# A fused graph-convolution and attention kernel: the steep branch of the leaky ReLU as one VectorE operation per group, and hW evacuated by VectorE with its bias row added there

## Chip, cores and metric

One core of a Trainium2 chip runs the kernel. The time is the device time of one execution in microseconds (us). Three runs of the kernel before were made, and their median is what the prediction is held against.

## What is computed

There are 64 graphs of 128 nodes with 128 features, and an integer adjacency matrix for each. Cut to what matters (D = 128):

```python
h = maximum(layernorm(x), 0)
x = x + relu(relational_conv(h, adj))       # here: only relation 1 occurs, the loop weights
h = maximum(layernorm(x), 0)
hW = h @ W_w.T + W_b
q, k = hW @ Q_w.T + Q_b, hW @ K_w.T + K_b
e = q @ k.T / sqrt(D)
e = where(e >= 0, e, 0.2 * e)               # the leaky ReLU
e = where(adj == 0, -1e9, e)
x = x + relu(softmax(e) @ hW)
```

## The kernel before, in words

The graphs go in 16 groups of PER = 4, so that a tile of a group is 128 partitions x 512 columns. Every engine runs its own program, slot by slot (`slots`, L102); in slot c it does the work of several neighbouring groups, each at another stage. Most slots run in a loop of four slots each; the first and the last are written out. Semaphores alone tie the engines together. There is no planner: each engine's order is the order of the calls in its slot function, and a waiting instruction holds all behind it on its engine.

- VectorE (`vector_slot`, L568), in slot c: `scores_to_logits` of group c-2, `second_norm` of c-1 (four L476), `gated_values` of c (L523, writes vals), `first_norm_stats` of c+2 (L466, L471), `residual` of c (L533, waits for agg), `invert_sums` of c-2 (L549), `second_norm_stats` of c (L466, L471), `first_norm` of c+2 (four L476).
- TensorE (`tensor_slot`, L688), in slot c: turn the second norm of c-1, turn p of c-2, `relational_sum` of c (L638, waits for vals), `v_product` (L648), `hw_product` (L658, L660) and `scores_product` (L671, L673) of c-1, `gates_products` of c+1 (L604, L606), turn the first norm of c+2, `weighted_sum` of c-2 (L685).
- ScalarE (`scalar_slot`, L437), in slot c: relu of the first norm (c+1) and the second (c-1), `attention` of c-3, `v_to_sbuf` of c-1 (L388), `count_plain` of c-1, `hw_to_sbuf` of c-1 (L407), `pT_to_sbuf` of c-2, `exponentials` of c-1 (L425), `gate_tanh` of c+1 (L435). The exponentials there work on the logits that VectorE makes in its next slot, and the tanh behind them is what `gated_values` of that slot waits for.
- GpSimd (`pool_slot`, L335): the mask of c (L303), the one-hot of c+1 (L313), the inverse deviations (L329, L332) of both norms, and the last addition of c-3 (L322).
- SyncE issues loads and stores, none of which the change touches.

The places that the change touches:

- `scores_to_logits` (L497). The scores of a group lie in the PSUM bank b_e. For each of its four graphs one tensor_scalar (L508) writes steep = max(-0.8 * e, column), with the 129th column of hW as a value per partition, and one fused add-and-minimum (L513) writes the logits and their row minimum, with a read of the accumulator behind it. The two kinds alternate: steep 0, steep 1, logits 0, steep 2, logits 1, and so on. Every logits operation signals, and ScalarE starts the exponential of a graph at its signal.
- `hw_product` (L650) writes the group's hW (4 x 129 columns) into the two banks b_hg. The bias row comes in by two bf16 matmuls (L658): `spread` is filled with 1/32, and `parts` holds the row split into three bf16 parts of 32 partitions each. `gates_products` writes its own result into the same banks and so waits (L601) until hW is evacuated.
- `hw_to_sbuf` (L400) is the evacuation, by ScalarE.
- Ahead of the slots the bias rows are split: `rows`, `rest`, `high`, `middle`, `parts`, 385 columns wide, by VectorE for 384 of them (L815 to L826) and by ScalarE for the last (L790 to L803). TensorE waits for the latter (L884) before its first slot.

## Time and profile before

| what | us |
|---|---|
| runs | 174.83, 175.57, 176.66 |
| median | 175.57 |
| span of the profiled execution | 172.4 |
| TensorE busy in it | 150.0 (87%) |
| VectorE busy in it | 137.7 (80%) |
| ScalarE busy in it | 113.5 (66%) |
| GpSimd busy in it | 109.3 (63%) |

The profile gives one execution, from its first to its last instruction; that span is the only time recorded for it, and the median of the runs lies 3.2 us above it (174.83 to 176.66 is 2.4 to 4.3 above). The mean granted clock of TensorE in it is 0.984 of full speed.

### The profile page before, as it was taken

The page shows a single profiled execution, that of the slowest core. Times are in us where ns is not written, and L with a number is a line of the kernel's source. Part 1 is how long each engine was busy: PE and PEld are TensorE (multiplying, and loading weights), DVE is VectorE, ACT ScalarE, POOL GpSimd, SP SyncE. Part 2 cuts the span into 40 slices and gives each one's busy share as a digit, 9 for nine tenths or more (in the row PEclk, how much of TensorE's full clock was granted, in tenths as well). Part 3 has the DMA queues.
Part 4 walks back from the last instruction along what each step waited for, and adds up shares of the span by engine and source line. Part 5 has one row for each costly group of instructions (what it writes and reads, how often), then busy time and mean ns, then how long its engine had stood idle before and what let it go on. Part 6 is the DMA issues. An engine that isn't in the chain of part 4 may idle for free.

```text
span 172.4 us, 3973 instructions
## 1 busy us (share of the span) xinstructions
PE 150.0 (87%) x988; PEld 122.9 (71%) x988; DVE 137.7 (80%) x639; ACT 113.5 (66%) x339; POOL 109.3 (63%) x122
## 2 busy tenths in 40 slices
PE   6777969799999999999999999999999999969500
PEld 2346758587878788888888887889797988746400
DVE  0697899999999999999999999999999676664210
ACT  3124367487877778786868686869696968587700
POOL 3339687474778878787878787878787854530200
PEclk9999999999999999999999999999999999999985
DMA  3990204040303323232415141505050202040040
GB/s 96 255 258 0 63 4 122 0 123 1 116 11 92 93 85 103 75 110 59 123 41 144 50 133 32 151 24 159 23 159 0 61 0 61 0 124 1 0 122 13
DMA packets 26961, 13.29 MB, mean 77 GB/s; under 512 B 1344, under 2 KB 26944, under 8 KB 26944
## 3 DMA queue, kind: packets, MB, share of 16 engines
q1 hardware_dynamic: 26512, 12.92, 26.3%
q10 hardware_dynamic: 432, 0.20, 0.4%
q8 instruction: 5, 0.08, 0.2%
q14 instruction: 12, 0.10, 0.2%
HBM read 8.91 MB, written 4.19 MB: 76 GB/s over the span
## 4 chain that ended last, share of the span: by engine, by line
PE 39%; DVE 35%; issue 13%; POOL 3%; DMA 3%; ACT 2%; DVEq 0%; ACTq 0%; SPq 0%; POOLq 0%
DVE pool_of_tiles L476 14%; PE b_agg L638 9%; PE b_h L586 6%; DVE bn L466 6%; PE b_pT L586 4%; DVE steep L508 4%; PE b_e L673 4%; PE b_v L648 4%; PE b_hg L660 4%; DVE logits L513 3%; PE b_hg L606 3%; DMA pool_of_tiles<-in_x 3%; POOL rstd L332 3%; DVE mv L471 2%; DVE neg_max L513 2%
## 5 line engine op out<-in xcount | busy, mean ns | idle before, releaser
L476 DVE TENSOR_SCALAR pool_of_tiles<-pool_of_tiles,mv,rstd 128x128 f32<-128x128 f32 x128 | 42.7, 445 | 2.9 <-POOL rstd L332 2.8
L332 POOL TENSOR_TENSOR rstd<-var_eps,minus_half 128x4 f32<-128x4 f32 x32 | 33.3, 1041 | 2.7
L425 ACT ACTIVATE p<-logits,neg_max 128x128 f32<-128x128 f32 x64 | 25.4, 397 | 12.7 <-DVE neg_max L513 12.7
L329 POOL TENSOR_SCALAR var_eps<-mv 128x4 f32<-128x4 f32 x32 | 8.2, 256 | 39.6 <-DVE mv L471 39.6
L606 PE MATMUL b_hg<-w_hg,pool_of_tiles 128*128 128x256 f32 x128 | 32.8, 379 | 0.0
L466 DVE BATCH_NORM_STATS2 bn<-pool_of_tiles 128x6 f32<-128x128 f32 x128 | 27.8, 278 | 5.9 <-DMA pool_of_tiles<-in_x 5.8
L606 PEld LDWEIGHTS b_hg<-w_hg,pool_of_tiles 128*128 128x128 f32 x128 | 24.3, 190 | 4.4
L322 POOL TENSOR_TENSOR pool_of_tiles<-att,pool_of_tiles 128x512 f32<-128x512 f32 x15 | 19.0, 1269 | 10.0 <-ACT att L375 10.0
L313 POOL TENSOR_SCALAR onehot<-adj 128x512 f32<-128x512 int32 x16 | 23.8, 1490 | 1.3
L303 POOL TENSOR_SCALAR masked<-adj 128x512 bf16<-128x512 int32 x16 | 24.1, 1509 | 0.0
L508 DVE TENSOR_SCALAR steep<-b_e,hW 128x128 f32<-128x128 f32 x64 | 20.8, 346 | 3.9 <-PE b_e L673 3.4
L660 PEld LDWEIGHTS b_hg<-w_hw,pool_of_tiles 128*128 128x128 f32 x128 | 16.8, 191 | 5.5 <-issue 5.3
L660 PE MATMUL b_hg<-w_hw,pool_of_tiles 128*128 128x129 f32 x128 | 18.6, 275 | 0.0
L375 ACT ACTIVATE att<-b_pv,rinv 128x128 f32<-128x128 f32 x60 | 17.0, 373 | 1.2 <-PE b_pv L685 1.2
L513 DVE CUSTOM_DVE_ANT_0 logits<-b_e,steep 128x128 f32<-128x128 f32 x64 | 17.8, 285 | 0.0
L388 ACT ACTIVATE vT<-b_v,v_bias 128x512 f32<-128x512 f32 x16 | 11.0, 687 | 10.0 <-PE b_v L648 10.0
L673 PEld LDWEIGHTS b_e<-pool_of_tiles,vT 128*128 128x128 f32 x128 | 16.8, 192 | 0.6
L638 PE MATMUL b_agg<-vals,onehot 128*128 128x128 f32 x128 | 17.1, 277 | 0.0
L648 PE MATMUL b_v<-pool_of_tiles,w_v 128*128 128x512 f32 x32 | 16.5, 597 | 0.7 <-ACT pool_of_tiles L361 0.7
L673 PE MATMUL b_e<-pool_of_tiles,vT 128*128 128x128 f32 x128 | 16.9, 275 | 0.0
L685 PE MATMUL b_pv<-hW,pT 128*128 128x128 f32 x120 | 15.9, 276 | 0.2 <-ACT pT L415 0.2
L638 PEld LDWEIGHTS b_agg<-vals,onehot 128*128 128x128 f32 x128 | 15.5, 192 | 0.3 <-DVE vals L523 0.2
(102 smaller groups left out, 257.9 us busy)
## 6 DMA issues: line engine op xcount, KB each, us to landing
pool_of_tiles<-in_x SPq DMA_DIRECT2D x16, 256.0 KB, 3.5
adj<-in_adj SPq DMA_DIRECT2D x16, 256.0 KB, 2.9
out<-pool_of_tiles SPq DMA_DIRECT2D x15, 256.0 KB, 3.0
out<-pool_of_tiles SPq DMA_DIRECT2D x2, 128.0 KB, 2.3
rows<-in_L_gnn_b_loop ACTq DMA_DIRECT2D x1, 64.0 KB, 3.3
rows<-in_L_gnn_bg_loop ACTq DMA_DIRECT2D x1, 64.0 KB, 3.8
W_loop<-in_L_gnn_W_loop SPq DMA_DIRECT2D x1, 64.0 KB, 3.8
rows<-in_L_gnn_W_b ACTq DMA_DIRECT2D x1, 64.0 KB, 4.6
```

The lines of the kernel that those rows point to most:

```text
L303: pool.tensor_scalar(masked[r][:, :], adj[g % RING][:, :], 0.0, None, ALU.is_equal)\
L313: pool.tensor_scalar(onehot[r][:, :], adj[g % RING][:, :], 1.0, None, ALU.is_equal)\
L332: pool.tensor_tensor(rstd[k][:, :], var_eps[k][:, :], minus_half[:, :], ALU.pow)\
L425: ins = nc.scalar.activation(graph(p[r], b), graph(logits[r], b), ACT.Exp, bias=neg_max[r][:, b:b + 1], scale=-1.0, accum_out=p_sum[r][:, ...
L466: ins = nc.vector.bn_stats(bn[k][:, b, :], graph(tile, b))
L476: ins = nc.vector.tensor_scalar(graph(tile_out, b), graph(tile, b), mv[k][:, b, 0:1], rstd[k][:, b:b + 1], ALU.subtract, ALU.mult)
L508: nc.vector.tensor_scalar(graph(steep, b), graph(b_e, b), SLOPE - 1.0, hW[r][:, b, D:D + 1], ALU.mult, ALU.max).then_inc(S["steep"], 1)
L513: nc.vector.tensor_tensor_reduce(graph(logits[r], b - 1), graph(b_e, b - 1), graph(steep, b - 1), -1.0, 3.0e38, ALU.add, ALU.min, neg_max[ ...
L606: ins = nc.tensor.matmul(hg_view[:, b, :], graph(h0T[r], b), w_hg[:, :], start=False, stop=b % 2 == 1)
L638: ins = nc.tensor.matmul(graph(b_agg, b), graph(onehot[r], b), graph(vals[r], b), start=True, stop=True)
L660: ins = nc.tensor.matmul(hg_view[:, b, 0:D + 1], graph(h1T[r], b), w_hw[:, :], start=False, stop=b % 2 == 1)
L673: ins = nc.tensor.matmul(graph(b_e, b), graph(vT[r], b), graph(h1T[r], b), start=False, stop=b == PER - 1)
```

## The change

The steep branch becomes one scalar_tensor_tensor of 128x512 for the group, with the column of hW broadcast along each graph's 128 columns; one wait for it follows, and then the four logits operations. The evacuation of hW moves from ScalarE to VectorE, behind `second_norm_stats` and ahead of `first_norm`, as one tensor_tensor of 128x516 that adds the bias row, broadcast over the four graphs, from `rows`. The two bias matmuls of `hw_product` go, and each of its four products starts its own accumulation; a wait for the evacuation of the group before is added there. ScalarE's evacuation no longer stands in its slot. The split of the bias rows shrinks to 256 columns, and ScalarE's seven small operations ahead of the slots go; TensorE's wait there is for 3 instead of 7. The fallback program for other relations, which does not run here, uses the same functions.

```diff
@@ -184,10 +184,10 @@
         w_v = sb("w_v", [128, 128])
         v_bias = sb("v_bias", [128, 1])
         rows = sb("rows", [128, 3 * D + 1])
-        rest = sb("rest", [128, 3 * D + 1])
-        high = sb("high", [128, 3 * D + 1], BF16)
-        middle = sb("middle", [128, 3 * D + 1], BF16)
-        parts = sb("parts", [128, 3 * D + 1], BF16)
+        rest = sb("rest", [128, 2 * D])
+        high = sb("high", [128, 2 * D], BF16)
+        middle = sb("middle", [128, 2 * D], BF16)
+        parts = sb("parts", [128, 2 * D], BF16)
         over = sb("over", [128, GROUPS])
         over_row = sb("over_row", [128, 1])
         flag = sb("flag", [1, 1], I32)
@@ -397,15 +397,6 @@
                 nc.scalar.activation(counted_out[:, :], adj[g % RING][:, :], ACT.Square, bias=minus_half[:, 0:1],
                                      accum_out=at).then_inc(S["counted"], 1)
 
-        def hw_to_sbuf(act, S, j, g):
-
-            if has(j, g):
-                r = g % 2
-                act.wait_ge(S["hw"], lin(j, g, plus=1))
-                wait(act, S, "pv", lin(j, g, plus=-1))
-                wait(act, S, "logits", lin(j, g, PER, -PER))
-                nc.scalar.activation(hW[r][:, :, :], hg_view[:, :, 0:D + 1], ACT.Copy).then_inc(S["hwS"], 1)
-
         def pT_to_sbuf(act, S, j, g):
 
             if has(j, g):
@@ -440,7 +431,6 @@
                 relu_second(act, S, j, c - 1)
                 exponentials(act, S, j, c - 2)
                 v_to_sbuf(act, S, j, c - 1)
-                hw_to_sbuf(act, S, j, c - 1)
                 pT_to_sbuf(act, S, j, c - 2)
                 count_plain(act, S, j, c - 1)
                 exponentials(act, S, j, c - 1)
@@ -454,7 +444,6 @@
             attention(act, S, j, c - 3)
             v_to_sbuf(act, S, j, c - 1)
             count_plain(act, S, j, c - 1)
-            hw_to_sbuf(act, S, j, c - 1)
             pT_to_sbuf(act, S, j, c - 2)
             if not ends(j, c, 0):
                 exponentials(act, S, j, c - 1)
@@ -501,18 +490,24 @@
                 wait(dve, S, "p", lin(j, g, plus=-1))
                 dve.wait_ge(S["hwS"], lin(j, g, plus=1))
                 wait(dve, S, "scores", lin(j, g, plus=1))
-                for b in range(PER + 1):
-                    if b < PER:
-
-
-                        nc.vector.tensor_scalar(graph(steep, b), graph(b_e, b), SLOPE - 1.0, hW[r][:, b, D:D + 1],
-                                                ALU.mult, ALU.max).then_inc(S["steep"], 1)
-                    if b >= 1:
-                        dve.wait_ge(S["steep"], lin(j, g, PER, b))
-                        apart(dve, j, passed)
-                        nc.vector.tensor_tensor_reduce(graph(logits[r], b - 1), graph(b_e, b - 1), graph(steep, b - 1),
-                                                       -1.0, 3.0e38, ALU.add, ALU.min,
-                                                       neg_max[r][:, b - 1:b]).then_inc(S["logits"], 1)
+                nc.vector.scalar_tensor_tensor(by_graph(steep), by_graph(b_e), SLOPE - 1.0,
+                                               hW[r][:, :, D:D + 1].to_broadcast([128, PER, D]), ALU.mult, ALU.max)\
+                    .then_inc(S["steep"], 1)
+                dve.wait_ge(S["steep"], lin(j, g, plus=1))
+                apart(dve, j, passed)
+                for b in range(PER):
+                    nc.vector.tensor_tensor_reduce(graph(logits[r], b), graph(b_e, b), graph(steep, b), -1.0, 3.0e38,
+                                                   ALU.add, ALU.min, neg_max[r][:, b:b + 1]).then_inc(S["logits"], 1)
+
+        def hw_to_sbuf(dve, S, j, g):
+
+            if has(j, g):
+                r = g % 2
+                dve.wait_ge(S["hw"], lin(j, g, plus=1))
+                wait(dve, S, "pv", lin(j, g, plus=-1))
+                nc.vector.tensor_tensor(hW[r][:, :, :], hg_view[:, :, 0:D + 1],
+                                        rows[:, 2 * D:3 * D + 1].unsqueeze(1).to_broadcast([128, PER, D + 1]), ALU.add)\
+                    .then_inc(S["hwS"], 1)
 
         def gated_values(dve, S, j, g):
 
@@ -577,6 +572,7 @@
             residual(dve, S, j, c, extra)
             invert_sums(dve, S, j, c - 2)
             second_norm_stats(dve, S, j, c)
+            hw_to_sbuf(dve, S, j, c - 1)
             first_norm(dve, S, j, c + 2)
             if ends(j, c, 2):
                 add_last_attention(dve, S)
@@ -653,12 +649,9 @@
                 r = g % 2
 
                 pe.wait_ge(S["vals"], lin(j, g, plus=2) if not isinstance(j, int) else min(g + 2, GROUPS))
+                wait(pe, S, "hwS", lin(j, g))
                 for b in range(PER):
-                    if b % 2 == 0:
-                        nc.tensor.matmul(hg_view[:, b:b + 2, 0:D + 1], spread[:, :], twice(parts[:, 2 * D:3 * D + 1]),
-                                         start=True, stop=False)
-                    ins = nc.tensor.matmul(hg_view[:, b, 0:D + 1], graph(h1T[r], b), w_hw[:, :], start=False,
-                                           stop=b % 2 == 1)
+                    ins = nc.tensor.matmul(hg_view[:, b, 0:D + 1], graph(h1T[r], b), w_hw[:, :], start=True, stop=True)
                 ins.then_inc(S["hw"], 1)
 
         def scores_product(pe, S, j, g):
@@ -787,20 +780,6 @@
                                      scale=SCALE * (1.0 - SLOPE)).then_inc(scores_folded, 1)
                 gate_tanh(act, main, 0, 1)
 
-                s = slice(3 * D, 3 * D + 1)
-                act.wait_ge(scores_folded, 3)
-                nc.scalar.activation(high[:, s], rows[:, s], ACT.Copy).then_inc(scores_folded, 1)
-                act.wait_ge(scores_folded, 4)
-                nc.scalar.activation(rest[:, s], high[:, s], ACT.Identity, bias=rows[:, s], scale=-1.0)\
-                    .then_inc(scores_folded, 1)
-                act.wait_ge(scores_folded, 5)
-                nc.scalar.activation(middle[:, s], rest[:, s], ACT.Copy).then_inc(scores_folded, 1)
-                act.wait_ge(constants, CONSTANTS)
-                act.wait_ge(scores_folded, 6)
-                nc.scalar.activation(parts[0:32, s], high[0:32, s], ACT.Copy)
-                nc.scalar.activation(parts[32:64, s], middle[32:64, s], ACT.Copy)
-                nc.scalar.activation(parts[64:96, s], middle[64:96, s], ACT.Identity, bias=rest[64:96, s],
-                                     scale=-1.0).then_inc(scores_folded, 1)
                 slots(act, lambda j, c: scalar_slot(act, main, j, c), -3, 1, first=1)
 
             @block.vector
@@ -808,7 +787,7 @@
                 start_counts(dve, main, "rinv", "logits")
                 first_norm_stats(dve, main, 0, 0)
 
-                s = slice(0, 3 * D)
+                s = slice(0, 2 * D)
                 dve.wait_ge(rows_in, 48)
                 nc.vector.tensor_scalar(rows[:, 0:D], rows[:, 0:D], 0.5, None, ALU.mult).then_inc(folded, 1)
                 dve.wait_ge(folded, 1)
@@ -881,7 +860,7 @@
 
                 gates_products(pe, main, 0, 1)
                 turn_first_norm(pe, main, 0, 2)
-                pe.wait_ge(scores_folded, 7)
+                pe.wait_ge(scores_folded, 3)
                 slots(pe, lambda j, c: tensor_slot(pe, main, j, c), -2, 2, first=1)
                 pe.wait_ge(flagged, 2)
                 pe.wait_ge(main["x1"], GROUPS)
```

## Rows read from the trace of the kernel before

**Rows 1.** The page, part 1: busy time, share of the span, instructions.
```profile
PE 150.0 (87%) x988; PEld 122.9 (71%) x988; DVE 137.7 (80%) x639; ACT 113.5 (66%) x339; POOL 109.3 (63%) x122
```

**Rows 2.** Busy time by window, two of seven slots: length, then each engine.
```profile
82.91:91.64 8.73, 8.56 (x62) 7.35 (x61) 8.21 (x41) 6.78 (x21) 6.84 (x8) 1.00 0.30 85
...
118.82:127.33 8.51, 8.51 (x60) 7.34 (x60) 8.04 (x40) 6.77 (x21) 6.73 (x8) 1.00 0.29 88
```

**Rows 3.** Timeline, VectorE, one slot: start us, us, engine, line.
```profile
80.49 0.61 DVE L508 TENSOR_SCALAR steep<-b_e,hW 128x128 f32<-128x128 f32 x2
...
81.03 0.29 DVE L513 CUSTOM_DVE_ANT_0 logits<-b_e,steep 128x128 f32<-128x128 f32 x1
...
81.98 0.28 DVE L513 CUSTOM_DVE_ANT_0 logits<-b_e,steep 128x128 f32<-128x128 f32 x1
...
82.25 0.29 DVE L513 CUSTOM_DVE_ANT_0 logits<-b_e,steep 128x128 f32<-128x128 f32 x1
...
82.47 1.48 DVE L476 TENSOR_SCALAR pool_of_tiles<-pool_of_tiles,mv,rstd 128x128 f32<-128x128 f32 x4
...
83.87 0.67 DVE L523 SCALAR_TENSOR_TENSOR vals<-th,b_hg 128x512 f32<-128x512 f32 x1
...
86.03 0.69 DVE L533 SCALAR_TENSOR_TENSOR pool_of_tiles<-b_agg,pool_of_tiles 128x512 f32<-128x512 f32 x1 [0.18 <-PE b_agg L638]
...
86.64 0.17 DVE L549 RECIPROCAL rinv<-p_sum 128x4 f32<-128x4 f32 x1
...
87.78 0.38 DVE L471 BATCH_NORM_AGGREGATE mv<-bn 128x2 f32<-128x6 f32 x4 [0.15 <-DVE bn L466]
...
88.08 1.09 DVE L476 TENSOR_SCALAR pool_of_tiles<-pool_of_tiles,mv,rstd 128x128 f32<-128x128 f32 x4
...
89.22 0.61 DVE L508 TENSOR_SCALAR steep<-b_e,hW 128x128 f32<-128x128 f32 x2
```

**Rows 4.** Timeline, the other engines in the same slot.
```profile
81.37 0.40 ACT L425 ACTIVATE p<-logits,neg_max 128x128 f32<-128x128 f32 x1 [0.84 <-DVE neg_max L513]
...
82.29 1.51 POOL L303 TENSOR_SCALAR masked<-adj 128x512 bf16<-128x512 int32 x1
...
82.71 0.39 ACT L425 ACTIVATE p<-logits,neg_max 128x128 f32<-128x128 f32 x1
...
83.09 0.57 ACT L435 ACTIVATE th<-b_hg 128x512 f32<-128x512 f32 x1
...
84.01 0.66 PE L586 MATMUL b_h<-ident,pool_of_tiles 128*128 128x128 f32 x4 [0.17 <-DVE pool_of_tiles L476]
...
87.25 0.28 PE L658 MATMUL b_hg<-parts,spread 128*128 128x258 bf16 x1
...
87.36 0.61 PE L660 MATMUL b_hg<-w_hw,pool_of_tiles 128*128 128x129 f32 x4
...
88.19 0.59 ACT L407 ACTIVATE hW<-b_hg 128x516 f32<-128x516 f32 x1
...
88.92 0.38 PE L604 MATMUL b_hg<-parts,spread 128*128 128x512 bf16 x1
```

**Rows 5.** Groups of instructions by line, VectorE.
```profile
L817 DVE TENSOR_TENSOR rest<-rows,high 128x384 f32<-128x384 f32 x1 | 0.6, 558 | 0.0
```

**Rows 6.** Chain of waits, turns of the second norm (one per slot).
```profile
31.35 0.66 PE b_h L586 x4
...
110.26 0.66 PE b_h L586 x4
...
135.84 0.62 PE b_h L586 x4
```

**Rows 7.** Timeline, the head.
```profile
10.85 0.55 DVE L825 TENSOR_TENSOR parts<-rest,middle 32x384 bf16<-32x384 f32 x1
...
22.83 0.42 PEld L586 LDWEIGHTS b_h<-ident,pool_of_tiles 128*128 128x128 f32 x4 [1.72 <-ACT parts L802]
```

**Rows 8.** Timeline, the tail.
```profile
157.08 0.61 DVE L508 TENSOR_SCALAR steep<-b_e,hW 128x128 f32<-128x128 f32 x2 [2.23 <-PE b_e L673]
```

## The prediction

> **What bounds the kernel now.** I read the busy shares first, then the busy time slot by slot, then one slot in the timeline, then the chain of waits. The reader should see in the shares that TensorE (87%) and VectorE (80%) are both near full, while ScalarE has a third of its time free [rows 1]. A slot in the middle lasts 8.73 us. In a late one (8.51 us) TensorE is busy for all 8.51 [rows 2]. Seven slots were read so: four of 8.72 to 8.80 us, then three of 8.51 to 8.56, each with 8.5 us of TensorE.
>
> The timeline says who sets the 8.73. From one steep branch to the next (80.49 to 89.22) VectorE goes from operation to operation with three idle moments: 0.18 us ahead of the residual, where it waits for agg, and twice 0.15 us between the batch-norm statistics and their aggregation [rows 3]. TensorE meanwhile waits 0.17 us for VectorE's second norm [rows 4]. So the slot is a loop: second norm on VectorE, turns and agg on TensorE, residual and all the rest on VectorE, with VectorE nearly full in it. TensorE alone would need 8.51. Whatever VectorE gains or loses in the loop moves the slot, down to TensorE's floor. The second norm is turned at 31.35 in slot 2, at 110.26 in slot 11 and at 135.84 in slot 14 [rows 6]: nine intervals of 8.77 on average, then three of 8.53.
>
> **The evacuation of hW, added to VectorE.** No row shows a tensor_tensor of 128x516 from PSUM. The nearest is the residual, 128x512 from PSUM and SBUF: 0.69 us long, and the next operation starts 0.61 us after it began [rows 3]. The only wide tensor_tensor before, 128x384 in SBUF, took 558 ns [rows 5], which lies on the same line (128 columns fewer, 0.13 us less). I take +0.61 us a slot. It stands between the aggregation (87.78) and `first_norm` (88.08). Its input, hW in PSUM, is complete at 87.36 + 0.61 = 87.97 [rows 4], and 0.22 us sooner without the two bias matmuls, as each holds TensorE's queue for 0.11 us (87.25 to 87.36) [rows 4]. So it does not wait, and nothing hides it: behind it in VectorE's queue stand `first_norm` and the whole of the next slot. Bounds: 0.59 us, what ScalarE needs for the same elements [rows 4], and 0.69 us, if it overlaps with no neighbour; over 13 slots that is 0.3 us less or 1.0 us more.
>
> **The steep branch, taken out of VectorE.** Four steep operations start 0.27 us apart (80.49, then 81.03 for the first logits behind two of them), and steep with logits takes 82.47 - 80.49 = 1.98 us [rows 3]. The one operation should last 0.69 us and free the engine after 0.60, like the residual. By that VectorE saves 4 x 0.27 - 0.60 = 0.48 us. But it gives some back: the first logits operation now waits until all 512 columns are written. Such a wait for an operation just ahead costs 0.15 us of idle time in these loops (statistics to aggregation) [rows 3]. Before, this was covered by the next steep. So the logits start at 0.69 + 0.15 = 0.84 us, where they started at 0.54. Four of them at 0.22 (82.25 to 82.47) to 0.27 us (81.98 to 82.25) end at 1.7 to 1.9 us, where they ended at 1.98.
>
> **What takes most of that back: the tanh.** ScalarE starts the first exponential 0.34 us after the first logits began (81.03 to 81.37). Four exponentials and then the tanh follow; when nothing holds them they start 0.38 to 0.39 apart (82.71, 83.09), and the tanh lasts 0.57 [rows 4]. Counted from the first steep, the tanh would end at 0.84 + 0.34 + 4 x 0.39 + 0.57 = 3.31, and vals, which needs it, starts at 3.35. Before, vals started at 83.87 - 80.49 = 3.38 [rows 3]. VectorE itself would be ready at 1.7 to 1.9 + 1.40 (second norm) = 3.1 to 3.3. So it stands still until the tanh is done, and only 0.03 us is left of the saving at this point. The next gain is the wait for agg: from vals to the residual there were 2.16 us, 0.18 of it idle. TensorE gets the second norm earlier, at 3.1 to 3.3, and needs 2.16 us more from there to the end of agg (83.87 to 86.03), so agg is ready at 5.2 to 5.5. VectorE's own work ends at 3.35 + 1.98 = 5.33. I take 5.33, where it was 5.54: 0.21 us saved in all. From residual to steep there were 89.22 - 86.03 = 3.19 us; with hW 3.80. The new slot is 5.33 + 3.80 = 9.13 us, +0.40.
>
> **TensorE.** The bias matmuls give 0.22 us a slot. `gates_products` now needs hW out of the banks: VectorE starts at 88.08 and ends at 88.77, so gates could start near 88.8, and it started at 88.92 [rows 4]. The floor would be 8.51 - 0.22 = 8.29, far under 9.13, so neither the saving nor this wait counts in the loop. The added wait for the group before in `hw_product` asks for an evacuation made a slot earlier, so it costs nothing. ScalarE loses 0.48 us a slot (0.59 busy), but it waits 0.84 us for VectorE ahead of the exponentials anyway [rows 4]: nothing.
>
> **Head and tail.** VectorE's split narrows by 128 columns. Of that, the three operations on its path, the last 0.55 us long [rows 7], give some 0.13 + 2 x 0.03 = 0.2 us. ScalarE's seven small operations held TensorE for 1.72 us until 22.83 [rows 7], but the second norm that TensorE turns there is ready only then, too: nothing. In slot 14 and in the tail the scores are on the path, because VectorE waits there for b_e, 2.23 us in the tail [rows 8]; each gets 0.22 us from the bias matmuls. The tail gives 0.1 of it back, since the exponentials start 0.3 us later but then run 0.39 apart. Together -0.2 - 0.2 - 0.1 = -0.5 us.
>
> **The sum.** Ten intervals (1 to 10, held by VectorE) x 0.40 = +4.0. Three (11 to 13), held by TensorE at 8.51, rise to 9.13: 3 x 0.62 = +1.9. Edges -0.5. In all +5.4 us on a span of 172.4, which becomes 177.8. The span lies 3.2 us under the median of the runs, and what lies around it (launch and end) is untouched, so 175.57 + 5.4 = 181.0 us.
>
> **Rivals.**
> 1. The tanh and the wait inside the branch don't bind, and the whole 0.48 us stays: +0.13 us a slot, 10 x 0.13 + 3 x 0.35 - 0.5 = +1.9 us, 177.4 us. For it: ScalarE has slack in total. Against it: rows 4 show the exponentials and the tanh as a chain hung on the first logits. 14%.
> 2. Faster, through TensorE's floor. Beside the 0.48 us, the wait for agg (0.18) goes, and the second norm gets off GpSimd's mask operation: its four operations take 1.40 us beside it, where `first_norm`'s take 1.09 [rows 3], and the mask (82.29) starts 0.18 us ahead of it [rows 4]. Then the slot is 8.73 + 0.61 - 0.48 - 0.18 - 0.31 = 8.37: 10 x -0.36 + 3 x -0.14 - 0.5 = -4.5 us, 171.1 us. It decides where the tanh ends before 2.6 us behind the first steep; the rows give 3.31. 4%.
> 3. Slower, through GpSimd's mask. hW delays VectorE by 0.61 us against GpSimd, whose work hangs on the statistics ahead of it. The mask, 1.51 us long, would then run from 1.19 to 2.70 us behind the first steep. The second norm would start at 1.7, inside it; if it were held to the mask's end it would finish at 2.70 + 1.09 = 3.79, agg at 5.95, and the slot would be 9.75: 10 x 1.02 + 3 x 1.24 - 0.5 = +13.4 us, 189.0 us. Against it: before, the second norm began 0.18 us into the mask and had all but finished when the mask ended at 83.80 [rows 3, 4]. 5%. (The Trainium skill states this as a rule, SBUF — State Buffer, section Who interferes with whom: of a VectorE operation in a two-port mode and a GpSimd operation, the one that issues second blocks until the first is done. By that rule the time is rival 3's. The trace does not agree, as four second-norm operations run under one mask.)
>
> The forecast's own case has 70%: 178.9 us if the 0.15 us wait is nothing (13 x 0.15 less), 182.9 if the logits keep 0.27 us and agg ends at 5.48. The rest, 7%, is a slack or a stall that I don't see, half to each side.
>
> **Range and chances.** The unknown costs at their ends: all of the 0.48 us kept gives 177.4; nothing saved gives 10 x 0.61 + 3 x 0.83 - 0.5 = +8.1, so 183.7. I take this as the range. A measurement of this kernel tells about 1% (1.8 us) from no change. Faster by over 1% is rival 2, 4%. Within 1% (up to 177.3) is half of rival 1 and a little of the rest, 9%. Slower has 87%.
>
> **What would show it.** Right: slots near 9.1 us throughout, also the late ones; a hW operation of 0.69 us on VectorE ahead of `first_norm`; one steep of 0.69 us and the first logits 0.84 us behind its start; vals released by the tanh, not by VectorE; TensorE with some 0.8 us idle a slot. The steps fail if the logits follow steep at once, if vals starts well before 3.3 us, or if the second norm's four operations leave 1.1 to 1.4 us. The forecast is wrong if the middle slots stay under 8.9 us.

## The result and the profile after

| | before | changed |
|---|---|---|
| median of four runs, us | 175.74 (174.83 to 176.66) | 180.57 (179.54 to 181.34) |
| ratio, 95% interval | | 1.028 (1.022 to 1.034) |
| span of the profiled execution, us | 172.4 | 179.6 |

The change costs 4.8 us. (The four runs of before are the three of the prediction's median and one more, 175.90.) Ratios and intervals, here and below, compare only the executions within 1.5% of the fastest of their kernel; the medians take in all. The spans differ by 7.2 us, and that is not the change alone: around the changed kernel's span lie 1.7 us (181.34 - 179.6), so if as much lies around the other, that execution took some 174.1 us, less than any run listed. The profiled execution of the changed kernel was the slowest of its four. So the two traces have to be compared stretch by stretch.

The page, busy shares and the two rows of the slices that tell most:

```profile
PE 152.2 (85%) x944; PEld 123.4 (69%) x956; DVE 138.0 (77%) x607; ACT 100.8 (56%) x317; POOL 109.4 (61%) x122
...
PEclk9958988999999999999999999999999999999965
```

VectorE is busy for as long as before (138.0 against 137.7 us, [rows 1]): what hW adds, the merge takes off. Only ScalarE got emptier, by 12.7 us. So the busy sums alone would say that nothing was lost. PEclk has two dips near the start, the 5 and 8 of the third and fourth slice and the two 8s behind the next 9; in both the clock fell to half of full speed (0.50 from 10 to 14 us and from 26 to 28 us).

The timeline of the changed kernel over one slot, VectorE with the rows that release it, GpSimd's mask, and TensorE's turn of the second norm:

```profile
85.26 0.68 DVE L493 SCALAR_TENSOR_TENSOR steep<-b_e,hW 128x512 f32<-128x512 f32 x1
...
86.14 0.29 DVE L499 CUSTOM_DVE_ANT_0 logits<-b_e,steep 128x128 f32<-128x128 f32 x1 [0.19 <-DVE steep L493]
...
86.47 0.40 ACT L416 ACTIVATE p<-logits,neg_max 128x128 f32<-128x128 f32 x1 [2.12 <-DVE neg_max L499]
...
86.50 1.54 POOL L303 TENSOR_SCALAR masked<-adj 128x512 bf16<-128x512 int32 x1
...
86.99 1.21 DVE L465 TENSOR_SCALAR pool_of_tiles<-pool_of_tiles,mv,rstd 128x128 f32<-128x128 f32 x4
...
88.03 0.57 ACT L426 ACTIVATE th<-b_hg 128x512 f32<-128x512 f32 x1
...
88.25 0.66 PE L582 MATMUL b_h<-ident,pool_of_tiles 128*128 128x128 f32 x4
...
88.64 0.69 DVE L518 SCALAR_TENSOR_TENSOR vals<-th,b_hg 128x512 f32<-128x512 f32 x1 [0.44 <-ACT th L426]
...
90.57 0.69 DVE L528 SCALAR_TENSOR_TENSOR pool_of_tiles<-b_agg,pool_of_tiles 128x512 f32<-128x512 f32 x1
...
92.62 0.66 DVE L508 TENSOR_TENSOR hW<-b_hg,rows 128x516 f32<-128x516 f32 x1
...
93.19 1.13 DVE L465 TENSOR_SCALAR pool_of_tiles<-pool_of_tiles,mv,rstd 128x128 f32<-128x128 f32 x4
...
94.22 0.68 DVE L493 SCALAR_TENSOR_TENSOR steep<-b_e,hW 128x512 f32<-128x512 f32 x1
```

Read it as in [rows 3]. The first logits start 0.88 us behind steep (0.54 before), the exponentials and the tanh follow on ScalarE, and vals starts at 88.64, after 0.44 us of idle time, as the tanh ends at 88.60. That is 3.38 us behind steep, exactly as before. The residual comes 1.93 us later, without a wait (before 2.16, 0.18 of it idle), and from there to the next steep go 3.65 us (3.19 before). The slot is 8.96 us, where it was 8.73.

TensorE's turns of the second norm, slots 2, 11, 14, 15 and 16, in the changed kernel:

```profile
34.59 0.65 PE L582 MATMUL b_h<-ident,pool_of_tiles 128*128 128x128 f32 x4 [1.24 <-DVE pool_of_tiles L465]
...
115.11 0.66 PE L582 MATMUL b_h<-ident,pool_of_tiles 128*128 128x128 f32 x4
...
141.89 0.66 PE L582 MATMUL b_h<-ident,pool_of_tiles 128*128 128x128 f32 x4
150.51 0.66 PE L582 MATMUL b_h<-ident,pool_of_tiles 128*128 128x128 f32 x4 [0.36 <-DVE pool_of_tiles L465]
159.14 0.66 PE L582 MATMUL b_h<-ident,pool_of_tiles 128*128 128x128 f32 x4 [2.66 <-DVE pool_of_tiles L465]
```

Nine intervals of 8.95 us (8.77 in [rows 6]) and three of 8.93 (8.53): together 107.3 us against 104.5, so the loop gives +2.8. The interval from slot 14 to 15 gives +0.3 (8.62 against 8.35), and that from 15 to 16 +1.0 (8.63 against 7.62, the turns of before standing at 135.84, 144.19 and 151.81). The last one is new, and TensorE's 2.66 us of idle time marks it. The rest of the 7.2 us lies in the head (+1.6: the first load landed 1.2 us later) and in slot 1 (+1.6, beside the second dip of the clock). Of the 4.8 us between the medians, then, 4.1 are placed (2.8 + 0.3 + 1.0); the rest is not, and a dip of the clock in some executions can make it. Among the fourteen profiled executions of this document the dip in slot 1 stands in four of the eight with hW on VectorE (that slot took 10.0 to 10.4 us there, 8.4 to 8.5 in all others) and in none of the six with hW on ScalarE. That is too few to say that the change brings it.

Where the 1.0 us comes from is seen on VectorE and GpSimd in the timeline of the tail, first the kernel before, then the changed one:

```profile
149.64 1.27 POOL L322 TENSOR_TENSOR pool_of_tiles<-att,pool_of_tiles 128x512 f32<-128x512 f32 x1
149.70 2.06 DVE L476 TENSOR_SCALAR pool_of_tiles<-pool_of_tiles,mv,rstd 128x128 f32<-128x128 f32 x4 [1.47 <-POOL rstd L332]
...
151.91 1.27 POOL L322 TENSOR_TENSOR pool_of_tiles<-att,pool_of_tiles 128x512 f32<-128x512 f32 x1 [1.01 <-ACT att L375]
```

```profile
155.95 1.26 POOL L322 TENSOR_TENSOR pool_of_tiles<-att,pool_of_tiles 128x512 f32<-128x512 f32 x1
156.01 3.07 DVE L465 TENSOR_SCALAR pool_of_tiles<-pool_of_tiles,mv,rstd 128x128 f32<-128x128 f32 x4 [0.89 <-POOL rstd L332]
156.52 1.14 ACT L375 ACTIVATE att<-b_pv,rinv 128x128 f32<-128x128 f32 x4 [1.25 <-PE b_pv L678]
157.74 1.26 POOL L322 TENSOR_TENSOR pool_of_tiles<-att,pool_of_tiles 128x512 f32<-128x512 f32 x1 [0.53 <-ACT att L375]
```

The same four operations took 2.06 us before and 3.07 now. By duration (shortest, middle, longest in ns), from the view of one line, again first the kernel before, then the changed one:

```profile
L476 DVE TENSOR_SCALAR pool_of_tiles<-pool_of_tiles,mv,rstd x4: 333/334/1285, 149.7 to 151.4; 128x128 f32<-128x128 f32 x4
```

```profile
L465 DVE TENSOR_SCALAR pool_of_tiles<-pool_of_tiles,mv,rstd x4: 332/808/1353, 156.0 to 157.7; 128x128 f32<-128x128 f32 x4
```

An operation that takes 0.33 us took 1.28 beside GpSimd's first addition, in both kernels. In the changed one the last of the four, issued at 157.73, took 1.35 us beside the second addition. Before, the second addition began at 151.91, when the norm was over. Now it comes 0.5 us sooner against the norm. ScalarE's pT stands right behind its evacuation of hW before (148.85, 0.85 us ahead of the norm) and at 154.69, 1.32 us ahead of the norm, without it, and TensorE's product and att follow. The norm itself is not moved: it waits for GpSimd's rstd in both kernels and starts 1.84 to 1.85 us behind the aggregation, with hW on VectorE fitting into that wait.

### The profile page after: what moved, and what is told of

Same layout as the page of the kernel before. It is cut to its first block, busy times and chain, and to the rows that moved or that the text cites. A ratio compares the mean times of both kernels' runs of the same rounds, so it can differ in the third digit from the quotient of the medians.

```text
span 179.6 us, 3768 instructions
## 1 busy us (share of the span) xinstructions
PE 152.2 (85%) x944; PEld 123.4 (69%) x956; DVE 138.0 (77%) x607; ACT 100.8 (56%) x317; POOL 109.4 (61%) x122
## 4 chain that ended last, share of the span: by engine, by line
DVE 41%; PE 18%; issue 18%; ACT 11%; DMA 3%; POOL 2%; DVEq 1%; ACTq 1%; SPq 0%; POOLq 0%
DVE bn L455 12%; DVE pool_of_tiles L465 11%; ACT p L416 7%; DVE steep L493 5%; DVE mv L460 4%; PE b_agg L634 3%; DVE hW L508 3%; ACT th L426 3%; DMA pool_of_tiles<-in_x 3%; PE b_v L644 3%; DVE logits L499 2%; PE b_hg L602 2%; PE b_hg L654 2%; POOL rstd L332 2%; PE b_h L582 2%
## 5 line engine op out<-in xcount | busy, mean ns | idle before, releaser
L465 DVE TENSOR_SCALAR pool_of_tiles<-pool_of_tiles,mv,rstd 128x128 f32<-128x128 f32 x128 | 41.5, 428 | 2.9 <-POOL rstd L332 2.9
L416 ACT ACTIVATE p<-logits,neg_max 128x128 f32<-128x128 f32 x64 | 24.9, 390 | 30.4 <-DVE neg_max L499 30.4
L329 POOL TENSOR_SCALAR var_eps<-mv 128x4 f32<-128x4 f32 x32 | 7.5, 233 | 45.4 <-DVE mv L460 45.4
L303 POOL TENSOR_SCALAR masked<-adj 128x512 bf16<-128x512 int32 x16 | 24.8, 1549 | 0.4 <-PE b_e L666 0.4
L634 PE MATMUL b_agg<-vals,onehot 128*128 128x128 f32 x128 | 19.2, 295 | 0.6 <-DVE vals L518 0.4
L634 PEld LDWEIGHTS b_agg<-vals,onehot 128*128 128x128 f32 x128 | 16.2, 198 | 3.7 <-DVE vals L518 3.6
L644 PE MATMUL b_v<-pool_of_tiles,w_v 128*128 128x512 f32 x32 | 17.4, 626 | 0.7 <-ACT pool_of_tiles L361 0.7
L654 PE MATMUL b_hg<-w_hw,pool_of_tiles 128*128 128x129 f32 x128 | 17.0, 275 | 0.0
L582 PE MATMUL b_h<-ident,pool_of_tiles 128*128 128x128 f32 x64 | 10.5, 286 | 7.6 <-DVE pool_of_tiles L465 6.6
L499 DVE CUSTOM_DVE_ANT_0 logits<-b_e,steep 128x128 f32<-128x128 f32 x64 | 14.8, 287 | 2.5 <-DVE steep L493 2.3
```

What stands on the lines that cost most here:

```text
L303: pool.tensor_scalar(masked[r][:, :], adj[g % RING][:, :], 0.0, None, ALU.is_equal)\
L416: ins = nc.scalar.activation(graph(p[r], b), graph(logits[r], b), ACT.Exp, bias=neg_max[r][:, b:b + 1], scale=-1.0, accum_out=p_sum[r][:, ...
L465: ins = nc.vector.tensor_scalar(graph(tile_out, b), graph(tile, b), mv[k][:, b, 0:1], rstd[k][:, b:b + 1], ALU.subtract, ALU.mult)
L634: ins = nc.tensor.matmul(graph(b_agg, b), graph(onehot[r], b), graph(vals[r], b), start=True, stop=True)
L644: nc.tensor.matmul(b_v[:, :], w_v[:, :], h1T[r][:, :], start=True, stop=True).then_inc(S["v"], 1)
L654: ins = nc.tensor.matmul(hg_view[:, b, 0:D + 1], graph(h1T[r], b), w_hw[:, :], start=True, stop=True)
```

## Experiments

Each kernel ran beside the kernel before, whose median was 176.1, 175.9 and 176.2 us in the three sets. The mean slot below is that of the twelve intervals between slots 2 and 14 in the profiled execution (before 8.71, changed 8.94).

**The steep branch alone.** The kernel before, with the changed `scores_to_logits` and nothing else:

```diff
-                        nc.vector.tensor_scalar(graph(steep, b), graph(b_e, b), SLOPE - 1.0, hW[r][:, b, D:D + 1],
-                                                ALU.mult, ALU.max).then_inc(S["steep"], 1)
...
+                nc.vector.scalar_tensor_tensor(by_graph(steep), by_graph(b_e), SLOPE - 1.0,
+                                               hW[r][:, :, D:D + 1].to_broadcast([128, PER, D]), ALU.mult, ALU.max)\
+                    .then_inc(S["steep"], 1)
+                dve.wait_ge(S["steep"], lin(j, g, plus=1))
```

> The kernel before with the steep branch as one operation alone; hW stays with ScalarE. Theory (the tanh takes the saving back): vals starts 3.3 to 3.4 us behind the start of steep, released by the tanh, and the slot falls only because the wait for agg (0.18 us) goes and the second norm ends earlier, to TensorE's 8.5 us; 13 intervals, about 2 us less than before: 173.7. Rival (the whole 0.48 us is kept by VectorE): vals starts 2.9 to 3.1 us behind steep without a wait. Rival (one wide operation gains nothing at all): 175.6 and slots of 8.73.

Measured: 175.91 us, ratio 0.999 (0.994 to 1.004), mean slot 8.70: nothing, as the last rival had it. None of the three gave the reason. Its timeline:

```profile
99.76 0.69 DVE L504 SCALAR_TENSOR_TENSOR steep<-b_e,hW 128x512 f32<-128x512 f32 x1
...
100.43 1.27 POOL L322 TENSOR_TENSOR pool_of_tiles<-att,pool_of_tiles 128x512 f32<-128x512 f32 x1
...
101.49 1.79 DVE L476 TENSOR_SCALAR pool_of_tiles<-pool_of_tiles,mv,rstd 128x128 f32<-128x128 f32 x4
...
101.67 1.54 POOL L303 TENSOR_SCALAR masked<-adj 128x512 bf16<-128x512 int32 x1
...
102.54 0.57 ACT L435 ACTIVATE th<-b_hg 128x512 f32<-128x512 f32 x1
...
103.14 0.69 DVE L519 SCALAR_TENSOR_TENSOR vals<-th,b_hg 128x512 f32<-128x512 f32 x1
...
103.42 0.65 PE L582 MATMUL b_h<-ident,pool_of_tiles 128*128 128x128 f32 x4 [0.21 <-DVE pool_of_tiles L476]
```

The logits are done 1.73 us behind steep, 0.25 sooner than before, and the second norm starts 0.25 us sooner. But it ends no sooner: its four operations take 1.79 us where they took 1.48 [rows 3]. Taken one by one they are 0.35, 0.64, 0.33 and 0.72 us long. The first, which starts while GpSimd's addition still runs (to 101.70), has the length of an undisturbed one. The second and the fourth are held, and they end 0.72 and 1.62 us behind the start of GpSimd's mask. In the kernel before, the held ones end 0.70 and 1.59 us behind it (82.99 and 83.88, the mask starting at 82.29). In three of the six slots of this run between 66 and 111 us it is so; in the other three the first operation starts just 0.08 or 0.09 us ahead of the mask and ends 0.69 us behind the mask's start. In all six the norm is over only behind the mask.

So the mask sets when the second norm is done: TensorE's turn of it starts 1.75 us behind the mask's start here (103.42) and 1.72 before (84.01). The mask in turn stands behind GpSimd's addition and rstd, and starts 3.24 us behind VectorE's aggregation in both kernels (98.43 to 101.67, and 87.78 to 91.02). The merge shortens nothing on that path. The tanh ends at 103.11 and vals follows at once, 3.38 us behind steep as before. It isn't what holds agg: vals is complete at 103.83, and agg starts only at 104.35, behind the two turns.

**hW alone.** The changed kernel with the four separate steep operations, which is the diff above the other way round.

> The changed kernel with the four separate steep operations back; hW and its bias row stay with VectorE. Theory: hW costs 0.57 to 0.61 us a slot with nothing to cover it, vals is no longer held by the tanh, and the slot is 9.2 to 9.3 us: 2 to 4 us above the changed kernel, 183.5. Rival (the merge of steep brings nothing once hW is on VectorE, since the tanh sets vals anyway): slots of 8.95, 180.6.

Measured: 185.65 us, ratio 1.062 (1.055 to 1.068), mean slot 9.29, which is 0.58 us over the kernel before's. Nothing covers hW: from residual to steep 0.46 us are added, 0.57 for hW less 0.11 in `first_norm`. Against the changed kernel it is 0.35 us a slot and 5 us in all, more than the theory's 2 to 4. So beside hW the merge is worth 0.35 us a slot, though alone it is worth nothing. The timeline:

```profile
86.44 1.54 POOL L303 TENSOR_SCALAR masked<-adj 128x512 bf16<-128x512 int32 x1
...
87.17 1.57 DVE L465 TENSOR_SCALAR pool_of_tiles<-pool_of_tiles,mv,rstd 128x128 f32<-128x128 f32 x4
...
88.06 1.49 POOL L313 TENSOR_SCALAR onehot<-adj 128x512 f32<-128x512 int32 x1
...
88.80 0.65 PE L586 MATMUL b_h<-ident,pool_of_tiles 128*128 128x128 f32 x4 [0.74 <-DVE pool_of_tiles L465]
```

With hW on VectorE the norm comes later against GpSimd. Here it starts 0.73 us behind the mask and is caught by the one-hot as well: its third operation is 0.70 us long, and the turn starts 3.60 us behind steep (85.20). In the changed kernel the merge lets it start 0.49 us behind the mask; only its third operation is long (0.62 us), all four are over 0.15 us behind the mask, and the turn starts 2.99 us behind steep.

**The bias matmuls kept.** The changed kernel, with the bias row added on TensorE again, the split of the rows at 385 columns as before, and a plain copy on VectorE:

```diff
-                nc.vector.tensor_tensor(hW[r][:, :, :], hg_view[:, :, 0:D + 1],
-                                        rows[:, 2 * D:3 * D + 1].unsqueeze(1).to_broadcast([128, PER, D + 1]), ALU.add)\
+                nc.vector.tensor_copy(hW[r][:, :, :], hg_view[:, :, 0:D + 1])\
                     .then_inc(S["hwS"], 1)
...
+                    if b % 2 == 0:
+                        nc.tensor.matmul(hg_view[:, b:b + 2, 0:D + 1], spread[:, :], twice(parts[:, 2 * D:3 * D + 1]),
+                                         start=True, stop=False)
```

> The changed kernel with the bias matmuls kept on TensorE, the split at 385 columns, and hW evacuated by VectorE as a plain copy. Theory: TensorE's 0.22 us a slot is covered in the loop, so the slots stay at 8.9 to 9.0 us and the time within 1 us of the changed kernel's 180.6. Rival (with the bias matmuls gone TensorE falls idle more often and its clock drops near slot 1, which is where the time is lost): mean granted clock back to 0.98 or more and 1.5 to 2 us faster, 178.8.

Measured: 180.40 us, ratio 1.029 (1.023 to 1.035), mean slot 8.95, and a mean clock of 0.959 to 0.970 in its four executions (0.950 to 0.969 for the changed kernel). The two matmuls and the addition in the evacuation are worth nothing that this shows, and the rival's clock of 0.98 did not come back with them. The kernel before also ran at 0.952 to 0.985 in its many executions here.

**Steep in halves.** The changed kernel, two operations of 128x256, with the wait for each ahead of its two logits operations:

```diff
+                for h in range(2):
+                    two_graphs = slice(2 * h, 2 * h + 2)
+                    nc.vector.scalar_tensor_tensor(by_graph(steep)[:, two_graphs, :], by_graph(b_e)[:, two_graphs, :],
...
                 for b in range(PER):
+                    if b % 2 == 0:
+                        dve.wait_ge(S["steep"], lin(j, g, 2, b // 2 + 1))
+                        apart(dve, j, passed)
```

> The changed kernel with steep in two operations of 128x256. Theory: the first logits start at 0.55 to 0.6 us behind steep where they started at 0.88, so the tanh ends 0.25 to 0.3 us earlier and vals starts 3.1 us behind steep; slots of 8.7 to 8.75 us, 3 us less: 177.5. Rival (VectorE's count of operations sets the slot): 0.1 us more a slot for the further operation, 181.8.

Measured: the slots in the middle are 8.73 us (mean 8.79), as the theory said. The time does not show it cleanly: the median of ten is 179.69, two executions at a mean clock of 0.979 took 175.6 and 176.0 us, one at 0.973 took 177.7, and the seven at 0.943 to 0.965 took 179.5 to 181.0. The ratio, 1.005 (0.999 to 1.011), rests on the first three. The profiled execution (179.6) is one of the seven and has the clock at half speed both in slot 1, which took 10.0 us, and in the tail. So only the slot speaks for the theory: the further operation costs less than the earlier first logits bring.

**The tanh ahead of the fourth exponential.** The changed kernel, `gate_tanh` called from inside `exponentials`:

```diff
                 for b in range(PER):
+                    if b == PER - 1 and ahead_of_last is not None:
+                        ahead_of_last()
                     wait(act, S, "logits", lin(j, g, PER, b + 1))
...
-                exponentials(act, S, j, c - 1)
-            gate_tanh(act, S, j, c + 1)
+                exponentials(act, S, j, c - 1, lambda: gate_tanh(act, S, j, c + 1))
```

> The changed kernel with ScalarE's tanh issued ahead of the fourth exponential instead of behind it. In the changed kernel's slot vals waits 0.44 us for the tanh, but TensorE's two turns behind the second norm end only 0.05 us before agg may start. Theory (the tanh holds the slot): vals starts 0.4 us earlier and the slot falls to 8.5 to 8.6 us, 5 us less: 176. Rival (the second norm and its turn on TensorE hold agg just as late): vals starts earlier, but agg and the slot move by less than 0.1 us, 180.0 to 180.6.

Measured: 177.66 us, ratio 1.013 (1.006 to 1.021), mean slot 8.68. The timeline:

```profile
92.67 1.21 DVE L468 TENSOR_SCALAR pool_of_tiles<-pool_of_tiles,mv,rstd 128x128 f32<-128x128 f32 x4
...
93.32 0.58 ACT L428 ACTIVATE th<-b_hg 128x512 f32<-128x512 f32 x1
93.80 0.39 ACT L418 ACTIVATE p<-logits,neg_max 128x128 f32<-128x128 f32 x1
...
93.93 0.69 DVE L521 SCALAR_TENSOR_TENSOR vals<-th,b_hg 128x512 f32<-128x512 f32 x1
```

vals now starts 2.99 us behind steep (90.94), without a wait, and the slot falls by 0.26 us: less than the theory's 0.4, far more than the rival's 0.1. The tanh did hold the slot. Once it is away the second norm does: its turn starts 2.99 us behind steep as before, again behind the end of the mask, and agg starts right behind the two turns.

**The tail's additions behind the second norm.** The changed kernel:

```diff
+                if isinstance(j, int) and g in (GROUPS - 4, GROUPS - 3):
+                    pool.wait_ge(S["xn1"], GROUPS)
                 wait(pool, S, "att", lin(j, g, plus=1))
```

> The changed kernel with GpSimd's additions of groups 12 and 13 waiting for the second norm of group 15. Theory (an addition of GpSimd that reads SBUF and starts first holds VectorE's two-port second norm to its end): the four operations take 1.1 us instead of 3.07, and the kernel is 1.5 to 2 us faster, 178.8. Rival (the second norm is slow there for another reason, such as its own reads of rstd just written): no change, 180.6.

Measured: 176.12 us, ratio 1.000 (0.996 to 1.004); the expected 1.5 to 2 us became 4.4. In its timeline the norm is undisturbed:

```profile
153.60 1.11 DVE L467 TENSOR_SCALAR pool_of_tiles<-pool_of_tiles,mv,rstd 128x128 f32<-128x128 f32 x4 [0.89 <-POOL rstd L334]
...
154.79 2.50 POOL L324 TENSOR_TENSOR pool_of_tiles<-att,pool_of_tiles 128x512 f32<-128x512 f32 x2 [1.23 <-DVE pool_of_tiles L467]
```

The mean slot is unchanged (8.93), and the interval from slot 15 to 16 fell from 8.63 to 6.67 us. So 2.0 us are direct, and the rival is out. For the other 2.4 see the repeat below.

**GpSimd's addition a slot later.** Behind the one-hot, beside vals and the statistics; once with the merged steep, once in the kernel before as it is:

```diff
             one_hot(pool, S, j, c + 1)
+            if not is_last(j, c - 4):
+                add_attention(pool, S, j, c - 4)
             inverse_deviation(pool, S, j, c + 2, 0)
             inverse_deviation(pool, S, j, c, 1)
-            if not is_last(j, c - 3):
-                add_attention(pool, S, j, c - 3)
...
-            slots(pool, lambda j, c: pool_slot(pool, S, j, c), -3, 2)
+            slots(pool, lambda j, c: pool_slot(pool, S, j, c), -4, 2)
```

> The kernel before with the steep branch as one operation (as in the first experiment), and GpSimd's addition a slot later, behind the one-hot and so beside vals and the statistics. There, the second norm's first operation stood until the addition ended, and the four took 1.65 us where they took 1.40. Theory (the addition takes the merge's saving): the second norm takes 1.1 to 1.3 us, and the slot falls from 8.77 to TensorE's 8.5: 2 to 2.5 us less than before, 173.7. Rival (the tanh, which ended at the same moment, holds the slot alone): slots of 8.7 and over, 175.5 or more.

> The kernel before with nothing but GpSimd's addition a slot later, behind the one-hot: the control of the run with both. In the kernel before the addition ends 0.14 us ahead of the second norm, so the loop should not change by the move itself: 176.1 within 1 us in the theory, with some of it in either direction from the mask, which now starts 1.2 us sooner. Rival (the addition costs VectorE elsewhere in the slot too): as fast as the run with both, 173.7.

Measured: with the merge 174.28 us, ratio 0.990 (0.982 to 0.998), mean slot 8.57; without it 179.74 us, ratio 1.024 (1.014 to 1.035), mean slot 8.95. With the merge the slot falls and the time by 1.6 us, less than the theory's 2 to 2.5 and not by its mechanism. Of its timeline:

```profile
89.92 1.51 POOL L303 TENSOR_SCALAR masked<-adj 128x512 bf16<-128x512 int32 x1
...
91.03 1.43 DVE L476 TENSOR_SCALAR pool_of_tiles<-pool_of_tiles,mv,rstd 128x128 f32<-128x128 f32 x4
...
92.51 0.66 PE L582 MATMUL b_h<-ident,pool_of_tiles 128*128 128x128 f32 x4
...
92.67 0.69 DVE L519 SCALAR_TENSOR_TENSOR vals<-th,b_hg 128x512 f32<-128x512 f32 x1 [0.22 <-ACT th L435]
```

The expectation had the norm's first operation held by the addition, and 1.1 to 1.3 us for the four without it. In the slot of the steep branch alone shown above it was not held, and without the addition ahead the four take 1.43 us. What moved is the mask: with no addition ahead it starts 1.2 us sooner, the norm falls on its end and on the start of the one-hot, and the turn starts 3.22 us behind steep (89.29) where it was 3.66. vals starts 3.38 us behind steep, as before, now after a wait for the tanh: the tanh alone does not hold the slot.

The control missed both its theory and its rival: the move by itself costs 4 us. Its timeline says why:

```profile
92.74 1.80 DVE L476 TENSOR_SCALAR pool_of_tiles<-pool_of_tiles,mv,rstd 128x128 f32<-128x128 f32 x4
...
92.98 1.49 POOL L313 TENSOR_SCALAR onehot<-adj 128x512 f32<-128x512 int32 x1
...
94.11 0.67 DVE L523 SCALAR_TENSOR_TENSOR vals<-th,b_hg 128x512 f32<-128x512 f32 x1
...
94.60 0.66 PE L586 MATMUL b_h<-ident,pool_of_tiles 128*128 128x128 f32 x4 [0.49 <-DVE pool_of_tiles L476]
```

The mask and the one-hot start sooner, and the second norm falls across the one-hot. VectorE issues vals at 94.11, but the last of the four ends only at 94.54, just behind the one-hot (94.47), and TensorE waits 0.49 us for it. Two of the four are held, and they end 0.69 and 1.57 us behind the one-hot's start, as they did behind the mask's. A hold is not special to the addition, and it can stand in the length of one operation while the engine's next one is already under way.

**The changed kernel once more, and the tail's wait in the kernel before.** The first is unaltered, the second is the kernel before with the diff of the tail's additions.

> The changed kernel once more, unaltered, on the same chip as the three beside it. Held to the end of the tail's two additions, its second norm leaves TensorE idle for 2.7 us. Theory (the run with the tail's wait gained 2 us directly and the rest because TensorE's clock no longer falls behind that idle time): 180.6, with a half-clock stretch in slot 1 or the tail and a mean clock of 0.965 or less. Rival (that run was simply on a faster chip or in faster executions): 178 or less here.

> The kernel before with GpSimd's additions of groups 12 and 13 waiting for the second norm of group 15. Only the first of the two touched the norm there (four operations in 2.06 us). Theory: the interval from slot 15 to 16 falls from 7.6 to 6.7 us, and 1 us is gained: 175.0. Rival (the hold matters only in the changed kernel): 176.0.

Measured: the changed kernel 180.67 us, ratio 1.029 (1.018 to 1.040). It ran on another chip than the one with the tail's wait, but the kernel before took 176.22 us beside the former and 175.85 beside the latter, so the chip can explain at most some 0.4 of the 4.4 us. Busy time and granted clock in windows of its tail (the number behind the POOL column is the clock, 1.00 being full speed):

```profile
155.00:160.00 5.00, 1.66 (x8) 0.91 (x7) 4.27 (x13) 2.66 (x10) 2.13 (x2) 0.98 0.36 105
160.00:165.00 5.00, 5.00 (x30) 4.52 (x29) 1.38 (x3) 2.60 (x8) 0.00 (x0) 0.68 0.00 0
```

TensorE worked for 1.66 of 5 us while VectorE was held, and in the next 5 us the clock was at half speed (1.2 instead of 2.4 GHz) for some 3.4 us, just when the tail hangs on TensorE. Over all profiled executions such a stretch some 22 us ahead of the end stands in four of the six with the 8.6 us interval, in two of the four with 7.6, and in none of the four with 6.7. From slot 16 to the end went 22.1 us in this execution, which has the stretch, and 20.5 in the one of the changed kernel shown first (159.14 to 179.6), which has not; over all fourteen it is 21.7 to 22.1 us with the stretch and 20.2 to 20.7 without. So the stretch costs some 1.5 us where it falls. That makes the other 2.4 us of the tail's wait likely to be this clock in part; the rest stays open, and how often the clock falls was counted on few traces.

The wait in the kernel before: 175.02 us, ratio 0.996 (0.990 to 1.002), not told apart from none by the time. Its interval from 15 to 16 is 6.67 us instead of 7.62, and its mean slot 8.71, as before. With the wait this interval is the same in both kernels, so the hold makes all of the 1.0 us by which it differed.

**Two versions that may beat both.** One is the kernel before with three of the diffs above: the steep branch merged, the addition a slot later, the tail's wait. The other is the changed kernel with steep in halves, the early tanh and the tail's wait.

> The kernel before with the steep branch as one operation, GpSimd's addition a slot later and the tail's wait. Theory: slots of 8.5 us and the tail 1 us shorter: 173.2, 1.6% under the kernel before. Rival (the tail's gain is lost because the moved additions come due there together): 174.3, no better than without the wait.

> The changed kernel with its three takers removed: steep in two halves (first logits 0.2 us sooner), the tanh ahead of the fourth exponential, and the tail's wait. Theory: the gains of the three add up, as each frees another wait: slots of 8.4 to 8.5 us, the interval from slot 15 to 16 6.7 us: 172.5, under the kernel before by 2%. Rival (once vals is free, the second norm and TensorE's turns hold the slot, so that halves and early tanh share one gain): slots of 8.6 to 8.65 us, 174.5.

Measured: the former 174.06 us, ratio 0.993 (0.987 to 0.999), mean slot 8.58, the last interval 6.68. The latter 174.51 us, ratio 0.988 (0.979 to 0.998), mean slot 8.68, the last interval 6.67. Both lie about 1% under the kernel before, with the end of their intervals just short of 1, and they aren't told apart. In the former the theory's slot and tail interval came (8.5 and 1 us), but the time is the rival's: 0.2 us under the run without the tail's wait. In the latter the rival was right: halves gave 8.79 and the early tanh 8.68, both together 8.68. They remove the same wait, and behind it the second norm and its turn on TensorE hold agg (idle 0.18 us again ahead of the residual). With the halves the norm starts sooner, 1.50 us behind steep instead of 1.73, but more of its operations are then held, and its turn starts 2.95 us behind steep instead of 2.99: the mask ends it again.

## Why the prediction came out as it did

The forecast was 181.0 us, +5.4; measured are 180.57, +4.8. That the sum is right to 0.6 us is partly luck, as two terms missed in opposite directions: the loop costs less than forecast, and what lies around it costs where a gain was forecast. (The bound for a wait of nothing, 178.9, is off by 0.1: 181.0 less 13 x 0.15 is 179.0.)

- *Whatever VectorE gains in the loop moves the slot.* This premise failed. The steep branch alone takes 0.25 us off VectorE ahead of the second norm, and the slot stays at 8.70 us. The rows held a second path, from the aggregation through GpSimd's rstd, addition and mask to the end of the second norm.
- *The saving of steep is taken back by the tanh.* Right for the changed kernel. vals starts 3.38 us behind steep (forecast 3.35), after a wait for the tanh; the logits start 0.88 us behind it (0.84). Moving the tanh brought 0.26 us a slot. In the kernel with the steep branch alone the tanh ends at the same place, but the second norm holds agg.
- *hW costs its full time on VectorE.* Right in kind, 0.57 us instead of 0.61 (92.62 to 93.19); the row is 0.66 us long and overlaps its neighbour. The Trainium skill, VectorE: DVE Perf Modes, section The TRN2 errata, gives (N + 151) / 0.96 ns for an fp32 tensor_tensor, which makes an estimate of 695 ns for 516 columns. The row in the trace is 5% under it.
- *The slot.* Mis-sized. Forecast 9.13 us; it is 8.95. The term was residual to steep, 3.80 us, which measured 3.65: 0.04 from hW, and 0.11 because `first_norm` goes in 1.03 us instead of 1.14. Why it does is open; it is 1.02 or 1.03 us in the middle slots of the runs with hW on VectorE (changed, hW alone), and 1.13 or 1.14 in most with hW on ScalarE, with the steep branch merged or not. Another 0.05 came between vals and residual. So the ten intervals' +0.40 became +0.18, and the three late ones' +0.62 became +0.40. Twelve intervals gave +2.8 us where the forecast had +5.5. TensorE is idle for 0.36 us of a slot, not 0.8.
- *The edges.* This step failed, in sign. Forecast -0.5; the intervals from 14 to 16 alone gave +1.3. The bias matmuls gained nothing there, and removing an operation from the idle ScalarE was costed at nothing: it brought GpSimd's last addition forward, onto the second norm.
- *Rival 3, the hold by GpSimd.* It was given 5% on the ground that four operations run under one mask. In the changed kernel's slot it acts only in small: one of the four is held, to 0.62 us, and the norm's first operation does not stand until the mask ends. But a hold is real, and it decided the tail, the steep branch alone, the moved addition and the tail's wait. In the tails the operation beside an addition took 1.28 and 1.35 us instead of 0.33. The Trainium skill, SBUF — State Buffer, section Who interferes with whom, says that whichever of the two issues first has the shared ports for its whole instruction, and the other is blocked. There the trace agrees for the two of 1.28 us, which start 0.06 us behind the addition; the one of 1.35 us starts 0.01 us ahead of it in the records, too close to say which issued first. Beside the mask it does not agree: operations that start well inside it run in 0.33 to 0.36 us, and those that are held end 0.7 us behind its start or with it. The forecast generalised from the mask, while the kernel before's own tail had the full hold (1.28 us at 149.70).
- *TensorE and the bias matmuls.* Right: kept, they change nothing.

Argued from the timelines, and not shown by a run of its own, is that the mask's hold sets the end of the second norm. 39 slots of nine traces agree with it, and the runs with the moved addition shift the mask by 1.2 us and the held operations with it, but no run takes the mask itself away. Likewise read from the timelines alone is why the last addition comes sooner (ScalarE's pT without hW ahead of it); that it then costs the 1.0 us is shown by the two runs with the tail's wait.

## What to carry to other kernels

A faster operation on the full engine brings only what the next hold leaves of it. Here the tanh on ScalarE and the second norm, held beside GpSimd's mask, end within 0.3 us of each other in the kernel before, so each mend alone measured little. An operation removed from an idle engine isn't free either, as it moves all that hangs on it; ask which operations of VectorE and GpSimd will then meet. In a trace, look at the longest of a group and not at its mean: a hold stands in the duration of one operation, not as idle time.

## What the runs showed of the hardware

- A VectorE tensor_scalar from SBUF to SBUF, 128x128 f32, took 0.33 to 0.35 us undisturbed, and 1.28 and 1.35 us when it started with a 128x512 f32 addition of GpSimd (1.26 us). Started 0.16 to 0.25 us ahead of the end of such an addition, it took 0.35 us (three slots of the steep branch alone).
- Beside GpSimd's integer comparisons (the mask and the one-hot, 1.5 us each) it took 0.33 to 0.36 or up to 0.78 us: the held ones end some 0.7 us behind the start of the comparison or 0.1 us behind its end (39 slots of nine traces). When the last of four was held, the next operation (PSUM and one SBUF input) started 0.43 us before it ended.
- TensorE at half clock for some 3.4 us behind 2.7 us of idle time in the tail, in four of six traces; behind 1.2 us in two of four; and in none of the four in which that idle time was 0.7 us or less.
- A wait of VectorE for its own operation just ahead costs 0.19 us of idle time behind a 128x512 operation in the loop; the same wait with the other half's operation between the two doesn't show.
